# Feed-forward layers: V as the stationary operand, exponentials head by head, and a new order on all engines

### What does this kernel compute?

```python
def attn_layer(x, Wqkv, qs, ksc, Wo):            # 16 heads of 64
    q, k, v = split(x @ Wqkv, 3)                  # [8, 16, 128, 64] each
    q = rotary(l2norm(q) * qs); k = rotary(l2norm(k) * ksc)
    sim  = 8.0 * q @ k.T                          # masked: causal, a window of 32
    attn = softmax(sim, -1)
    return (attn @ v) @ Wo
def ffn_layer(x, g, bln, W1, b1, W2, b2):
    a, gate = split(layernorm(x) * g + bln) @ W1 + b1
    return a * gelu(gate) @ W2 + b2
for i in range(6):
    x = attn_layer(shift_tokens(x), ...) + x
    x = ffn_layer(shift_tokens(x), ...) + x
```

### What was edited?

V becomes the stationary operand: for each head the 64 columns of `v_tok` are loaded and `probT` of 128 columns passes through; even heads write PSUM partitions 0 to 63, odd heads 64 to 127, so that the result is already transposed. The transposes of `att`, its scaling on VectorE and the column of ones are gone. ScalarE computes the exponentials from PSUM, one instruction a head, with the negated maximum as bias and the row sum as accumulated output; VectorE scales the probabilities (1024 columns) by the reciprocals before they are transposed. The factor 8 of the scores moves into the rotary table. Each score half frees its PSUM banks after the exponentials, not after a subtraction. The order of all engines in the slot is new, some counters are split in two, and on GpSimd the `norm` is split in two parts within the rotation work.

```diff
-        (cos * scale, cos * scale), (sin * scale, -sin * scale),
+        (SCORE_SCALE * cos * scale, SCORE_SCALE * cos * scale), (SCORE_SCALE * sin * scale, -SCORE_SCALE * sin * scale),
...
ScalarE
-                def exp(n, sub):
-                    act.wait_ge(s_sub, sub)
-                    act.activation(prob[:, 1024 * n:1024 * n + 1024], prob[:, 1024 * n:1024 * n + 1024], ACT.Exp,
-                                   scale=8.0).then_inc(s_exp, 1)
+                def exp_of_heads(n):
+                    act.wait_ge(s_less, two + (n - 1))
+                    for h in range(8):
+                        at = (h % 4) * T
+                        ins = act.activation(prob[:, 1024 * n + h * T:1024 * n + (h + 1) * T],
+                                             bank[:, 2 + h // 4, at:at + T], ACT.Exp, bias=less_mx[:, n, h:h + 1],
+                                             scale=1.0, accum_out=den[:, n, h:h + 1])
+                    ins.then_inc(s_exp[n], 1)
...
VectorE
-                    dve.tensor_tensor(heads_of(att[:, a * FD:b * FD], b - a), o[:, :, 0:FD],
-                                      rd.unsqueeze(2).to_broadcast([P, b - a, FD]), ALU.mult).then_inc(att_ready, 1)
+                def maximum(n):
+                    dve.wait_ge(s_ready, two + (n - 1))
+                    dve.tensor_reduce(less_mx[:, n, :], scores, AX_X, ALU.max, negate=True).then_inc(s_less, 1)
+                def reciprocals(n):
+                    dve.wait_ge(s_exp[n], i)
+                    dve.reciprocal(rden[:, 8 * n:8 * n + 8], den[:, n, :]).then_inc(s_rden[n], 1)
+                def normalise(n):
+                    dve.wait_ge(s_rden[n], i)
+                    dve.tensor_tensor(rows_of(n), rows_of(n),
+                                      rden[:, 8 * n:8 * n + 8].unsqueeze(2).to_broadcast([P, 8, T]),
+                                      ALU.mult).then_inc(p_ready, 1)
...
TensorE
-                    for h in range(a, b):
-                        ins = pe.matmul(bank[:, 6 + c % 2, (h - a) * (FD + 1):(h - a + 1) * (FD + 1)],
-                                        probT[:, h, :], v_aug[:, par, h, :], start=True, stop=True)
+                    for m in range(4):
+                        for odd in (0, 1):
+                            h = 8 * c + 2 * m + odd
+                            ins = pe.matmul(bank[64 * odd:64 * odd + 64, 4 + c, m * T:(m + 1) * T], v_tok[:, par, h, :],
+                                            probT[:, h, :], start=True, stop=True)
...
-                def turn_att(c):
-                    pe.wait_ge(att_ready, 3 * i - 3)
-                    pe.wait_ge(pT_copied, four + (c - 5))
-                    transposed(bank[:, 4 + c, :], att, 512 * c, 4, attT_ready)
...
                 def masked(n):
-                    if n == 1 or mid:
-                        pe.wait_ge(s_sub, two + (n - 2))
+                    if n == 1:
+                        pe.wait_ge(s_exp[0], i)
+                    elif mid:
+                        pe.wait_ge(s_exp[1], i - 1)
                     mask(1)
```

More of the change, by code:

```diff
@@ L40 @@
 UNITS = DEPTH * NB
-PV_CUTS = [(0, 6), (6, 11), (11, 16)]
+SCORE_SCALE = 8.0
 BANK = 512
@@ L181, in program @@
         rden = sb("rden", [P, FH])
-        v_aug = sb("v_aug", [P, 2, FH, FD + 1])
+        less_mx = sb("less_mx", [P, 2, 8])
+        den = sb("den", [P, 2, 8])
+        v_tok = sb("v_tok", [P, 2, FH, FD])
         kvT = sb("kvT", [ODD + AL, 2, T])
@@ L372, in program @@
         v_ready = sem("v_ready")
-        qkT_ready = sem("qkT_ready")
-        qkT_copied = sem("qkT_copied")
+        qkT_ready = [sem("qT_ready"), sem("kT_ready")]
+        qkT_copied = [sem("qT_copied"), sem("kT_copied")]
         s_ready = sem("s_ready")
[L376 to L385, removed]
+        s_less = sem("s_less")
+        s_exp = [sem("s_exp%d" % n) for n in range(2)]
+        s_rden = [sem("s_rden%d" % n) for n in range(2)]
+        p_ready = sem("p_ready")
+        pT_ready = [sem("pT_ready%d" % n) for n in range(2)]
+        pT_copied = [sem("pT_copied%d" % n) for n in range(2)]
+        attT_ready = [sem("attT_ready%d" % n) for n in range(2)]
+        attT_copied = [sem("attT_copied%d" % n) for n in range(2)]
         o_ready = sem("o_ready")
@@ L709, in chunk, with unit_length @@
                     pool.tensor_tensor(o, c_, s_[:, :, ::-1, :], ALU.add).then_inc(rot_sum, 1)
+                def unit_length(c):
+                    eight = value(pool, 8 * i)
                     heads_summed = value(pool, four + (c + 1))
@@ L727, in norm, with add_bias @@
                     pool.tensor_tensor(rstd[:, 1:2], rstd[:, 0:1], halfs[:, 0:1], ALU.pow).then_inc(rstd_ready, 1)
+                def add_bias():
+                    half = place(pool, i - 2)[2]
                     pool.tensor_tensor(xmb[:, par, :], xm[:, par, :], one(b2, half), ALU.add).then_inc(xmb_ready, 1)
                 if new:
-                    twelve = value(pool, 12 * i)
                     four = value(pool, 4 * i)
-                    for c in range(4):
-                        chunk(c)
-                if mid:
-                    norm()
+                if new:
+                    rotated(0)
+                    unit_length(0)
+                    scaled(0)
+                    rotated(1)
+                    unit_length(1)
+                    scaled(1)
+                    rotated(2)
+                    unit_length(2)
+                    scaled(2)
+                    rotated(3)
+                if mid:
+                    deviation()
+                if new:
+                    unit_length(3)
+                if mid:
+                    add_bias()
+                if new:
+                    scaled(3)
             slots(pool, UNITS, 4, slot)
@@ L928, in probs @@
+                    act.copy(v_tok[:, par, 8 * c:8 * c + 8, :], heads_of(bank[:, c, :], 8)).then_inc(v_ready, 1)
                 def probs(c):
-                    act.wait_ge(pT_ready, four + (c - 7))
-                    act.copy(probT[:, 4 * c:4 * c + 4, :], heads_of(bank[:, 4 + c % 2, :], 4, T)).then_inc(pT_copied, 1)
+                    act.wait_ge(pT_ready[c % 2], two + (c // 2 - 3))
+                    act.copy(probT[:, 4 * c:4 * c + 4, :], heads_of(bank[:, 4 + c % 2, :], 4, T)).then_inc(
+                        pT_copied[c % 2], 1)
@@ L932, in turned @@
                 def turned(c):
-                    act.wait_ge(qkT_ready, four + (c - 3))
+                    act.wait_ge(qkT_ready[c % 2], two + (c // 2 - 1))
                     dst = (qT, kT)[c % 2]
                     h = 4 * (c // 2)
[L937 to L943, removed]
@@ L947, in slot, with attended, normed @@
+                def attended(c):
+                    act.wait_ge(attT_ready[c], i - 1)
+                    act.copy(attT[:, 4 * c:4 * c + 4, :], heads_of(bank[:, 4 + c, :], 4, T)).then_inc(attT_copied[c], 1)
+                def normed():
                     layer = place(act, i - 3)[1]
@@ L950, in slot, with table, gelu, hidden @@
                                    bias=ln_b[:, bass.ds(layer, 1)]).then_inc(xnT_copied, 1)
+                def table(of, n):
+                    act.wait_ge(warm_ready, two + n)
+                    act.activation(warm[:, 1:2], warm[:, 0:1], of).then_inc(warm_ready, 1)
+                def gelu():
+                    act.wait_ge(gate_ready, i - 2)
+                    act.activation(gate_g[:], gate_in[:], ACT.Gelu).then_inc(gelu_ready, 1)
+                def hidden():
+                    act.wait_ge(hgT_ready, i - 2)
+                    act.copy(hgT[:, 0:2, :], heads_of(bank[:, 7, 0:2 * T], 2, T))
+                    act.copy(hgT[0:FI - 256, 2, :], bank[0:FI - 256, 7, 2 * T:3 * T]).then_inc(hgT_copied, 1)
+                if score:
+                    turned(0)
+                if new:
+                    square(0)
+                if score:
+                    turned(1)
                 if mid:
                     probs(0)
+                if ahead:
+                    bring(i + 1, 1 - par)
+                if new:
+                    square(1)
+                if mid:
                     probs(1)
-                    exp(1, two - 2)
+                if old:
+                    normed()
                 if score:
                     turned(2)
+                    exp_of_heads(0)
                     turned(3)
@@ L962, in slot @@
                     probs(3)
-                if score:
-                    exp(0, two - 1)
+                table(ACT.Gelu, 1)
+                if old:
+                    gelu()
                 if new:
                     square(3)
-                act.wait_ge(warm_ready, two + 1)
-                act.activation(warm[:, 1:2], warm[:, 0:1], ACT.Gelu).then_inc(warm_ready, 1)
+                table(ACT.Exp, 2)
+                if mid:
+                    attended(0)
+                    attended(1)
+                if old:
+                    hidden()
                 if new:
```

(174 more changed lines are left out.)

59 lines of the change are left out of this document (21 added, 38 removed).

### What did one profiled run look like?

One profiled execution on the slowest core, in us unless ns is written; L12 is line 12 of the kernel. 1 busy time (PEld: TensorE's weight loads), 2 busy tenths in 40 slices (PEclk: granted clock), 3 DMA queues, 4 the chain that ended last, 5 costly groups with the idle time before them and its releaser, 6 DMA issues.

```text
span 3240.0 us, 52326 instructions
## 1 busy us (share of the span) xinstructions
PE 2737.4 (84%) x12731; PEld 1679.3 (52%) x12841; DVE 2611.0 (81%) x7422; ACT 2198.7 (68%) x4098; POOL 2324.6 (72%) x2545
## 2 busy tenths in 40 slices
PE   5878788887888888888888879789999999999997
PEld 2334333343433334343433448657777777777776
DVE  4999999999999999999999973367777777777774
ACT  3777777777777777777777753357676676766765
POOL 6777777777777777777777740087877878777782
PEclk9999999999999999999999988889999999999998
DMA  5333433334333333433333340000010101010000
GB/s 133 72 73 70 78 72 72 72 72 75 70 77 72 72 72 71 77 70 75 72 72 73 70 121 1 1 1 1 0 37 0 37 0 37 0 37 0 0 0 7
DMA packets 368022, 163.09 MB, mean 50 GB/s; under 512 B 285166, under 2 KB 298228, under 8 KB 367220
## 3 DMA queue, kind: packets, MB, share of 16 engines
q1 hardware_dynamic: 367988, 162.65, 23.9%
HBM read 156.81 MB, written 5.80 MB: 50 GB/s over the span
## 4 chain that ended last, share of the span: by engine, by line
PE 40%; DVE 40%; issue 9%; ACT 7%; POOL 2%; DMA 1%; SPq 1%; DVEq 1%; POOLq 0%; ACTq 0%
PE bank L1368 9%; PE bank L1432 5%; PE bank L1613 5%; DVE bank L1065 4%; PE bank L1383 3%; DVE bank L1060 3%; ACT qkv_w L772 3%; PE bank L1691 3%; DVE sq L1040 3%; DVE bank L1040 3%; DVE rot_s L1281 3%; PE bank L1450 3%; DVE fix_trace L1131 2%; DVE ss L1284 2%; PE bank L1473 2%
## 5 line engine op out<-in xcount | busy, mean ns | idle before, releaser
L623 POOL TENSOR_TENSOR kT<-upto,xT 128x512 f32<-128x512 f32 x260 | 270.7, 1041 | 378.8 <-PE bank L1373 378.7
L1065 DVE TENSOR_REDUCE bank<-qkv_w 128x2 f32<-128x768 f32 x512 | 466.0, 955 | 88.5 <-ACT qkv_w L795 64.2
L1368 PE MATMUL bank<-diag_h,w_part 128*128 128x512 f32 x1024 | 374.4, 487 | 161.1 <-DVE bank L1060 161.1
L1065 DVE TENSOR_REDUCE qkv_w<-qkv_w 128x4 f32<-128x1536 f32 x256 | 448.1, 1750 | 47.5 <-ACT qkv_w L788 30.3
L1368 PEld LDWEIGHTS bank<-diag_h,w_part 128*128 128x128 f32 x1024 | 184.5, 190 | 409.7 <-issue 385.9
L709 POOL TENSOR_TENSOR qk<-rot_c,rot_s 128x512 f32<-128x512 f32 x192 | 244.8, 1275 | 207.7 <-DVE rot_s L1281 207.7
L1368 PE MATMUL bank<-diag_x,w_part 128*128 128x512 f32 x1032 | 385.1, 495 | 10.2 <-DMA diag_x<-diag_ring 10.2
L788 ACT COPY qkv_w<-bank 128x512 f32<-128x512 f32 x258 | 221.0, 857 | 249.9 <-PE bank L1368 249.9
L637 POOL TENSOR_TENSOR diag_h<-eye,part 128x512 fp32r<-128x512 f32 x384 | 389.1, 1042 | 0.0
L1383 PE MATMUL bank<-qT,wh 128*128 128x256 f32 (+1 forms) x768 | 255.4, 468 | 152.7 <-DVE qT L1047 151.7
L716 POOL TENSOR_TENSOR rs<-rs,halfs 128x8 f32<-128x8 f32 x192 | 320.4, 1669 | 16.0
(11 more groups left out here) (239 smaller groups left out, 6607.8 us busy)
## 6 DMA issues: line engine op xcount, KB each, us to landing
diag_x<-diag_ring SPq DMA_DIRECT2D x259, 512.0 KB, 6.7
qkv_w<-in_L_ffn_Wqkv SPq DMA_DIRECT2D x6, 1536.0 KB
diag_ring<-X SPq DMA_DIRECT2D x264, 4.0 KB, 5.4
diag_ring<-o_fin SPq DMA_DIRECT2D x8, 512.0 KB, 8.1
o_w<-in_L_ffn_Wo SPq DMA_DIRECT2D x6, 512.0 KB
w<-in_L_ffn_W SPq DMA_DIRECT2D x6, 341.0 KB
b<-in_L_ffn_b SPq DMA_DIRECT2D x6, 341.0 KB
w<-in_L_ffn_W SPq DMA_DIRECT2D x6, 128.0 KB
```

Source lines behind the costliest of these rows:

```text
L623: pool.tensor_tensor(tri[n][:, rows, :], upto[:].unsqueeze(1).to_broadcast([P, 4, D]), src[:, rows].unsqueeze(2).to_broadcast([P, 4, D]), ...
L1065: return dve.tensor_reduce((pre, bias_at[0])[n][:, a:b], chain[n][:, a:b, :], AX_X, ALU.add)
L1368: return pe.matmul(dst, w_part[:, n, w], diag[n][:, d, a:b, :].rearrange("p n k -> p (n k)"), start=False, stop=True, skip_group_check=True)
```

### What were the times without the change?

| what | before |
|---|---|
| time, median of 3 runs | 3237.13 us (3236.29 to 3239.09) |
| span of the profiled execution | 3240.0 us |
| PE busy over the span | 2737.4 us (84%) |
| DVE busy over the span | 2611.0 us (81%) |
| POOL busy over the span | 2324.6 us (72%) |
| ACT busy over the span | 2198.7 us (68%) |
| chain that ended last | PE 40%, DVE 40%, issue 9%, ACT 7% |

### Faster or slower?

Change in run time: -3.0%.

| what | before | after |
|---|---|---|
| time, median | 3238.11 us (4 runs, 3236.29 to 3239.3) | 3143.48 us (4 runs, 3138.81 to 3145.12) |
| ratio to before | | 0.9704 (95% interval 0.969 to 0.9718) |
| span of the profiled execution | 3240.0 us | 3143.3 us |
| one unit | 22.54 us | 20.62 us |
| busy in one unit: PE, DVE, ACT, POOL | 21.4, 16.9, 15.6, 17.8 us | 18.8, 16.0, 18.5, 19.7 us |

The kernel became 94.6 us faster, twice the 45 us that were forecast. The last two rows are windows of exactly two units, divided by two. The chain of waits after, in order of time (start, length, what), gives the length of a unit by the same block of output projections in three units. They alternate between 20.32 and 20.92 us, 20.62 on average, 1.92 less than in the earlier trace rows; 48 units of that are 92 us, so the whole gain lies in these units.

What follows compares the result with a forecast made beforehand. The prediction took TensorE as the bound before and ScalarE after: 21.6 us a unit, 0.95 less, times 48 gives 45 us, so 3192 us, in 8 of 10 cases 3115 to 3275 us; faster 0.60, same 0.09, slower 0.31.

Steps and rivals of the forecast that it cites:

- the 45 us that were forecast: Last third of the run: 0.95 us less in each unit, from 22.54 to 21.6 us, times 48 units.
- TensorE in its fixed order bounds the pace.: Last third, before the change: TensorE, busy 95% or 21.4 us a unit, sets the pace, handing over to VectorE once a unit.
- TensorE falls to about 18.9 us.: TensorE per unit: loses eight transposes (1.0 us); V products (3.9 us) run as column halves beside each other, like scores (2.3 us).
- GpSimd keeps its work.: GpSimd per unit in the last third: work unchanged by the change, busy 77% or 17.4 us before.
- ScalarE rises to 20.8 us and becomes the longest engine.: ScalarE per unit: 15.7 us, less two exponentials (2.1 us), plus sixteen of 128 columns at 452 ns (7.2 us).
- the feared 0.15 us a head: Case for slower: each accumulated row sum adds some 0.15 us, ScalarE needs 23.2 us, a unit 23.5 us; slower 0.31.
- The sum.: Unit after the change: ScalarE's 20.8 us with waits of its fixed order gives 21.6 us, 0.95 less than before.

### Why was the prediction right in direction and too small in size?

The main cause: before, GpSimd stood idle 4.0 us in each unit of 22.54 us, in a loop with VectorE. It worked through its four chunks of the rotation of Q and K, then computed the deviation for the layer norm. VectorE's norm waited for it, and stood ahead of the maximum and the subtraction of another unit's softmax; then came the first rotation, and only then GpSimd's first chunk. Busy 17.8, gaps 0.7 and wait 4.0 make up the whole unit. The new order on all engines, with the new softmax that takes the subtraction off VectorE, breaks this loop: GpSimd waits for no other engine any more. With the deviation alone put back behind GpSimd's last chunk, 1.8 us of wait a unit return and the kernel takes 3181.0 us in place of 3143.5. The rest of the old wait fits the maximum and the subtraction, 1.2 us each, which stood ahead of the rotation; no run puts these back, so the shares of order and softmax stay open.

The shorter TensorE work is the other half. With the old TensorE time put back under the new order the kernel takes 3201.8 us, bound by TensorE at 99% busy. With TensorE's work cut under the old order (two heads to a V product, six of the eight transposes left out) it takes 3230.2 us. So the new order and softmax alone are worth 35 us, the shorter TensorE work alone 7, both together 95. The trace fits that: before, the path through TensorE was only about 0.2 us a unit shorter than GpSimd's loop, so both had to become shorter.

That the direction came out right is in part luck. The forecast had TensorE as the bound before and ScalarE after, and neither was, and the only gain that it counted on, TensorE's shorter work, brings 7 us by itself.

- "TensorE in its fixed order bounds the pace." This step failed. TensorE was busy 95%, but with its work cut under the old order the kernel gained 0.13%. In units where the granted clock stayed at 1.00 TensorE was busy 19.7 us, waited 1.8 us for VectorE, and the unit took 22.56 us as before; GpSimd's wait stayed at 4.0 us. The share of 95% showed only that TensorE's own floor, 21.4 us, lay about 1 us below the pace. The prediction took the longest busy time for the bound and never asked what GpSimd, at 77%, was waiting for.
- "TensorE falls to about 18.9 us." Right: 18.8 us. The two column halves of the V products run beside each other, as the prediction said: a pass takes 62 ns, against 122 before and 130 for a transpose of as many columns.
- "GpSimd keeps its work." Wrong in time, though not in instructions: 17.8 became 19.7 us a unit, since VectorE's new scaling of the probabilities slows GpSimd's instructions beside it. With the scaling cut to one column a head, GpSimd's times were those of before and the kernel took 3110.0 us. The Trainium skill, "SBUF — State Buffer", section "Who interferes with whom", says that a VectorE instruction with two SBUF inputs contends with a GpSimd instruction that reads SBUF; the trace agrees, with 1.18 in place of 0.19 us for a sum of 128x1 elements.
- "ScalarE rises to 20.8 us and becomes the longest engine." This step failed too. ScalarE rises, but the sixteen exponentials, put at 452 ns each or 7.2 us, start 0.34 us apart and keep ScalarE busy 5.8 us in all, and the rest of its work takes some 0.7 us less. It has 18.5 us and comes third, behind GpSimd with 19.7 and TensorE with 18.8. The Trainium skill, "ScalarE: Activation LUTs", section "What ACT_TABLE_LOAD costs", gives 280 ns + 0.833 ns per element for an activation with a bias from a tile and an overlap of 93 ns between two; that is 387 ns by estimate for 128 columns, and the row shows 377. The overlap is smaller here: 377 ns long and 0.34 us apart, two heads overlap by about 30 ns. The accumulator's reading (217 ns) overlaps the next head, so the feared 0.15 us a head on top of the 452 ns did not come; what the row sums add by themselves no run separates.
- The sum. 21.6 us a unit was forecast (ScalarE's 20.8 and 0.8 of waits), 20.62 measured, because the longest engine is GpSimd, with 19.7 us and 1.0 of gaps, and not ScalarE. That GpSimd sets the pace after: eight transposes a unit put back on TensorE changed nothing (3142.4 us), while four short GpSimd instructions a unit left out gave 31 us (3112.3 us). The next limit lies close: with these four left out, or with the scaling cut, a unit takes 20.1 or 20.0 us and GpSimd waits for VectorE's statistics again. The prediction's chances did not fit its range either: it gave 0.31 to slower, at 3283 us by its own sum, and ended the range at 3275.

### What carries over to other kernels?

For every engine, add its busy time, its gaps and its longest wait over one period: where a single wait fills the period up, follow that wait back. If it returns to the same engine with no slack on the way, that loop holds the pace, even if another engine is busy 95%. Here shortening the busiest engine alone gave it a new wait, and breaking the loop by a new order made the gain possible. After a change price again the engines that it does not touch, by what will now run beside them.

### What did the runs show of the hardware?

- A product with a 64-column stationary operand, alternating between the two halves of the output partitions, took 62 ns a pass of 128 columns, less than half of the 130 ns that a transpose of 128 columns took (1.04 us for eight). With 128 stationary columns a pass of 65 columns took 122 ns and one of 130 columns 124 ns (1.49 us for twelve), nearly the same.
- A VectorE multiplication of two SBUF operands, 1024 columns, lengthened a GpSimd instruction that began after it by up to 1.0 us, nearly the same for a large and a small one (1.27 to 2.26 us at 512 columns, 0.19 to 1.18 at one). It took 1.24 us itself, and 1.73 or 2.26 where a GpSimd sum of 512 columns had begun before it.
- Leaving work out of TensorE can slow it: behind a wait of 1.8 us that the cut work had opened, one stretch ran at a granted clock of 0.59, and a projection took 2.02 us in place of 1.08. In five units in a row with the same wait the clock fell in two and stayed at 1.00 in three.
